# A ternary feed-forward stage with a Hadamard transform: the down product of a tile between the block transforms of later tiles

**Profile.** One profiled execution on the slowest core, in us unless ns is written; L12 is line 12 of the kernel. 1 busy time (PEld: TensorE's weight loads), 2 busy tenths in 40 slices (PEclk: granted clock), 3 DMA queues, 4 the chain that ended last, 5 costly groups with the idle time before them and its releaser, 6 DMA issues. The chain is left out here.

```text
span 1922.3 us, 28607 instructions
## 1 busy us (share of the span) xinstructions
PE 1754.0 (91%) x9993; PEld 1195.8 (62%) x10004; DVE 1143.4 (59%) x2651; ACT 979.6 (51%) x1895; POOL 346.7 (18%) x356
## 2 busy tenths in 40 slices
PE   5899999999999999998688886589999999998998
PEld 3455556875885786686445554456757667576555
DVE  4533247657766665776767786866565565654432
ACT  2211147757656656655666665446566475563110
POOL 1032213004024022211100440820020110200212
PEclk9899999999999999999899998899999999998999
DMA  6044120000000000002200001240000000000210
GB/s 255 12 148 141 36 78 1 1 1 11 1 1 12 1 1 1 1 1 88 90 1 13 2 1 73 94 124 1 1 12 1 11 1 1 1 1 1 75 36 33
DMA packets 21772, 65.60 MB, mean 34 GB/s; under 512 B 2960, under 2 KB 6000, under 8 KB 19200
## 3 DMA queue, kind: packets, MB, share of 16 engines
q1 hardware_dynamic: 21632, 63.79, 9.5%
HBM read 62.43 MB, written 1.34 MB: 33 GB/s over the span
## 5 line engine op out<-in xcount | busy, mean ns | idle before, releaser
L847 PE MATMUL l1x_ps_o<-l1x_probsT,l1x_v 128*128 128x128 f32 x1408 | 178.0, 275 | 0.0
L847 PEld LDWEIGHTS l1x_ps_o<-l1x_probsT,l1x_v 128*128 128x128 f32 x1408 | 167.4, 192 | 1.4 <-issue 1.4
L731 ACT ACTIVATE l1x_probs<-l1x_ps_s,l1x_small 128x640 f32<-128x640 f32 (+1 forms) x128 | 119.9, 937 | 84.4 <-DVE l1x_small L554 83.3
L722 ACT ACTIVATE l1x_probs<-l1x_probs,l1x_small 128x640 f32<-128x640 f32 (+1 forms) x128 | 112.9, 882 | 78.7 <-DVE l1x_small L574 78.4
L552 DVE TENSOR_REDUCE l1x_small<-l1x_ps_s 128x1 f32<-128x640 f32 (+1 forms) x128 | 113.7, 889 | 61.1 <-PE l1x_ps_s L822 60.9
L847 PE MATMUL l3x_ps_o<-l3x_probsT,l3x_v 128*128 128x128 f32 x1024 | 135.6, 275 | 0.0
L819 PE MATMUL l1x_ps_s<-l1x_kT,l1x_qT 128*128 128x512 f32 x256 | 133.0, 601 | 0.2
L819 PE MATMUL l3x_ps_s<-l3x_kT,l3x_qT 128*128 128x512 f32 x256 | 131.0, 593 | 0.0
L722 ACT ACTIVATE l3x_probs<-l3x_probs,l3x_small 128x512 f32<-128x512 f32 x128 | 92.5, 723 | 73.8 <-DVE l3x_small L574 73.8
L2169 ACT ACTIVATE l2x_probs<-l2x_masked,l2x_negmax 128x512 f32<-128x512 f32 x128 | 92.0, 721 | 66.4 <-DVE l2x_negmax L2011 66.1
L847 PEld LDWEIGHTS l3x_ps_o<-l3x_probsT,l3x_v 128*128 128x128 f32 x1024 | 124.6, 192 | 1.9 <-issue 1.4
(11 more groups left out here) (410 smaller groups left out, 3552.2 us busy)
## 6 DMA issues: line engine op xcount, KB each, us to landing
l0f_gate<-l0f_gate_rows SPq DMA_DIRECT2D x32, 256.0 KB
weights<-in_ctxT SPq DMA_DIRECT2D x10, 512.0 KB, 4.1
weights<-in_l0f_d SPq DMA_DIRECT2D x1, 2176.0 KB, 23.6
weights<-in_l0f_g SPq DMA_DIRECT2D x1, 2112.0 KB, 15.4
weights<-in_l0f_u SPq DMA_DIRECT2D x1, 2112.0 KB, 19.9
l0x_ctxT<-in_ctxT SPq DMA_DIRECT2D x4, 512.0 KB, 9.0
l0x_ctx<-in_ctx SPq DMA_DIRECT2D x4, 512.0 KB, 9.7
weights<-in_l1x_wq SPq DMA_DIRECT2D x1, 2048.0 KB, 7.9
```

The source lines that it names most:

```text
L722: nc.scalar.activation(value, value, ACT.Copy, scale=rinv[:, u:u + 1]).then_inc(shares_ready, 1)
L731: nc.scalar.activation(probs[:, x % 3, 0:keys(j)], src, ACT.Exp, bias=negmax[:, u:u + 1], scale=query_rs(u) if rope else -1.0, accum_out=r ...
L847: last = nc.tensor.matmul(ps_o[:, h, :], v[:, k, g * HD:(g + 1) * HD], probsT[:, u % 2, k, :], start=(k == 0), stop=(k == n - 1))
```

**Timings so far.**

| what | value |
| --- | --- |
| time, median of 3 runs | 1931.81 us (1926.17 to 1933.2) |
| profiled execution, own time / its span | 1924.42 us / 1922.3 us |
| first gate product of the stage starts | 1189.19 us |
| last `glu` (L1522) starts | 1229.39 us |
| last row maximum (L1529) starts | 1246.79 us |
| last work of the stage, the row statistics of tile 7, ends | 1269.25 us |
| 1220 to 1230: busy PE / DVE / ACT / POOL | 7.21 / 9.93 / 6.48 / 9.49 of 10 us |
| 1230 to 1240 | 3.94 / 9.32 / 4.12 / 9.32 of 10 us |
| 1248 to 1256 | 4.30 / 4.07 / 4.43 / 3.16 of 8 us, granted clock 0.50 |
| 1256 to 1264 | 7.06 / 7.08 / 3.56 / 2.24 of 8 us, granted clock 0.89 |
| GpSimd, one 128x256 sum or difference | 0.73 us, up to 1.2 us |
| VectorE, 128x512 sum of halves | 0.69 us, up to 1.24 us |
| VectorE, row maximum over 1024 | 1.22 us |
| down product of one tile (8 matmuls of 256 columns) | 1.04 us |

**Computes.**

```python
def act_quant(x):                      # per row, 8 bits
    scale = 128 / clip(max(abs(x)), 1e-5)
    return clip(round(x * scale), -128, 127) / scale
def weight_quant(w):                   # ternary
    scale = 1.0 / clip(mean(abs(w)), 1e-5)
    return clip(round(w * scale), -1, 1) / scale
def fwht(x):                           # Walsh-Hadamard over 1024, divided by sqrt(1024)
    ...
def bitlinear(x, w):   return act_quant(x) @ weight_quant(w).T
def h_bitlinear(x, w): return act_quant(fwht(x)) @ weight_quant(w).T
x = x + h_bitlinear(silu(bitlinear(xn, w_gate)) * bitlinear(xn, w_up), w_down)   # xn = layernorm(x)
```

**Modification.** In the stage with the Hadamard transform, the row factors are worked out tile by tile (`factors`), and rounding, clipping, transposition, down product and addition of a tile are placed in the block loop, which now runs over N + 11 steps. The four PSUM banks of `ps_e` are given out anew: bank 0 takes the transposed blocks, bank 1 the transposed hq and the down product, bank 2 the transform of a tile's first block, bank 3 that of its second. The second block is multiplied by a matrix of 256 columns made from the Hadamard matrix, which makes the first level of sums and differences in TensorE. GpSimd takes over the last level (sums of halves); all rounding is on ScalarE, and so is the copy of every hqT. `row_factors`, `glu`, `silu` and `products` stay as they are.

```diff
             def transpose_h(n):
                 pe.wait_ge(h_ready, n + 1)
-                if n >= 2:
-                    pe.wait_ge(hT_ready, n - 1)
...
+                if n:
+                    pe.wait_ge(hT_ready, n)
                 for k in range(FC // 2):
-                    last = nc.tensor.transpose(ps_e[:, n % 2, k * P:(k + 1) * P], hh[:, t, f * HF + k * P:f * HF + (k + 1) * P], ident[:])
+                    last = nc.tensor.transpose(ps_e[:, 0, k * P:(k + 1) * P], hh[:, t, f * HF + k * P:f * HF + (k + 1) * P], ident[:])
             def transform(n):
                 pe.wait_ge(hT_ready, n + 1)
-                if n >= 2:
-                    pe.wait_ge(had_taken, n - 1)
...
+                if n % 2 == 0:
+                    if t:
+                        pe.wait_ge(had_taken, t)
+                    for k in range(FC // 2):
+                        last = nc.tensor.matmul(ps_e[:, 2, k * P:(k + 1) * P], hT[:, 0, k * P:(k + 1) * P], had[:], start=True, stop=True)
+                else:
+                    if t:
+                        pe.wait_ge(four_added, 3 * t - 1)
+                    for k in range(FC // 2):
+                        last = nc.tensor.matmul(ps_e[:, 3, k // 2 * 2 * P:(k // 2 + 1) * 2 * P], hT[:, 1, k * P:(k + 1) * P],
+                                                had_two[:, k % 2].rearrange("p two d -> p (two d)"), start=(k % 2 == 0), stop=(k % 2 == 1))
...
             def transpose_hq(t):
                 pe.wait_ge(hq_ready, t + 1)
...
+                    if t:
+                        pe.wait_ge(y_added, t)
...
             # TensorE's loop
-            for s in range(N + (4 if hadamard else 0)):
+            for s in range(N + (10 if hadamard else 0)):
                 if s < N:
                     products(s)
...
                     if 1 <= s < N + 1:
                         transpose_h(s - 1)
                     if 3 <= s < N + 3:
                         transform(s - 3)
...
+                    if s >= 10 and s % 2 == 0 and (s - 10) // 2 < T:
+                        transpose_hq((s - 10) // 2)
+                    if s >= 11 and s % 2:
+                        down((s - 11) // 2)
...
             # ScalarE's loop
-            for s in range(N + (5 if hadamard else 2)):
+            for s in range(N + (11 if hadamard else 2)):
                 if s < N:
                     silu(s)
...
+                    if s >= 8 and s % 2 == 0 and (s - 8) // 2 < T:
+                        round_even((s - 8) // 2)
+                    if s >= 11 and s % 2 and (s - 11) // 2 < T:
+                        take_odd((s - 11) // 2)
                     if 2 <= s < N + 2:
                         take_hT(s - 2)
                     if 4 <= s < N + 4:
-                        take_had(s - 4)
+                        (take_half if s % 2 else take_blocks)((s - 4) // 2)
...
             # VectorE's loop
-            for s in range(N + (8 if hadamard else 1)):
+            for s in range(N + (11 if hadamard else 1)):
+                if hadamard and s >= 9 and s % 2 and (s - 9) // 2 < T:
+                    clip((s - 9) // 2)
+                if hadamard and s >= 12 and s % 2 == 0:
+                    dve.wait_ge(dve_chain, chain[0])
+                    add_y((s - 12) // 2)
+                    dve.wait_ge(y_added, (s - 12) // 2 + 1)
+                    take_moments(dve, (s - 12) // 2)
...
                 if s < N:
                     glu(s)
                 if hadamard:
-                    if 5 <= s < N + 5:
-                        add_fours(s - 5)
+                    if s >= 5 and s % 2 and (s - 5) // 2 < T:
+                        both_fours((s - 5) // 2)
+                    if s >= 6 and s % 2 == 0 and (s - 6) // 2 < T:
+                        add_fours((s - 6) // 2)
                     if s >= 7 and s % 2 and (s - 7) // 2 < T:
-                        add_halves((s - 7) // 2)
                         largest((s - 7) // 2)
+                        factors((s - 7) // 2)
...
             # GpSimd's loop, cut
+                for t in range(T + 1):
+                    if t < T:
+                        pool.wait_ge(had_taken, t + 1)
...
+                        nc.gpsimd.tensor_tensor(out[:, :, 0, :], two[:, :, 0, :], two[:, :, 1, :], ALU.add).then_inc(pairs_ready, 1)
+                        nc.gpsimd.tensor_tensor(out[:, :, 1, :], two[:, :, 0, :], two[:, :, 1, :], ALU.subtract).then_inc(pairs_ready, 1)
...
+                    if t:
+                        pool.wait_ge(four_added, 3 * t)
+                        pool.wait_ge(four_subtracted, t)
+                        a, b = fours[:, (t - 1) % 2, 0:HF], fours[:, (t - 1) % 2, HF:FF]
+                        nc.gpsimd.tensor_tensor(hh[:, t - 1, 0:HF], a, b, ALU.add).then_inc(h_turned, 1)
+                        nc.gpsimd.tensor_tensor(hh[:, t - 1, HF:FF], a, b, ALU.subtract).then_inc(h_turned, 1)
```

More of the change, by code:

```diff
@@ L1479, in ternary_feed_forward @@
             hT = sb("hT", [P, 2, HF])
-            blocks = sb("blocks", [P, 2, HF])
-            pairs = sb("pairs", [P, 2, HF])
+            had_two = sb("had_two", [P, 2, 2, P])
+            blocks, pairs = sb("blocks", [P, 2, HF]), sb("pairs", [P, 2, HF])
+            half = sb("half", [P, 2, 2 * P])
             fours = sb("fours", [P, 2, FF])
@@ L1493, in ternary_feed_forward @@
         (xqT_psum, xqT_ready, rows_ready, product_ready, gated_ready, h_ready, square_ready,
[L1494 removed]
+         hT_psum, hT_ready, had_two_ready, had_psum, half_ready, had_taken, pairs_ready, four_added, four_subtracted, h_turned, k_var, k_log, k_ready, sy_ready,
          h_rounded, hq_ready, hqT_psum, hqT_even, hqT_odd, y_ready, y_added) = (
@@ L1497, in ternary_feed_forward @@
                 "xqT_psum", "xqT_ready", "rows_ready", "product_ready", "gated_ready",
-                "h_ready", "square_ready", "hT_psum", "hT_ready", "had_psum", "had_taken", "pairs_ready", "four_added",
-                "four_subtracted", "h_turned", "k_var", "k_log", "k_ready", "sy_ready", "h_rounded", "hq_ready", "hqT_psum",
+                "h_ready", "square_ready", "hT_psum", "hT_ready", "had_two_ready", "had_psum", "half_ready", "had_taken", "pairs_ready", "four_added", "four_subtracted",
+                "h_turned", "k_var", "k_log", "k_ready", "sy_ready", "h_rounded", "hq_ready", "hqT_psum",
                 "hqT_even", "hqT_odd", "y_ready", "y_added"))
@@ L1529, in largest, with add_fours @@
                 link(nc.vector.tensor_reduce(row["hmax"][:, t:t + 1], hh[:, t], AX_X, ALU.max, apply_absolute_value=True))
-            def add_fours(n):
-                t, f = n // 2, n % 2
-                dve.wait_ge(pairs_ready, 2 * (n + 1))
+            def add_fours(t):
+                dve.wait_ge(pairs_ready, 2 * (t + 1))
                 if t >= 2:
                     dve.wait_ge(h_turned, 2 * (t - 1))
-                nc.vector.tensor_tensor(fours[:, t % 2, f * HF:f * HF + 2 * P], pairs[:, n % 2, 0:2 * P], pairs[:, n % 2, 2 * P:4 * P],
-                                        ALU.add).then_inc(four_added, 1)
@@ L1539, in add_halves @@
[L1539 to L1544, removed]
+                nc.vector.tensor_tensor(fours[:, t % 2, 0:2 * P], pairs[:, t % 2, 0:2 * P], pairs[:, t % 2, 2 * P:4 * P], ALU.add).then_inc(four_added, 1)
@@ new lines, in both_fours, with factors @@
+            def both_fours(t):
+                dve.wait_ge(half_ready, t + 1)
+                if t >= 2:
+                    dve.wait_ge(h_turned, 2 * (t - 1))
+                high = ps_e[:, 3, 2 * P:4 * P]
+                into = fours[:, t % 2, HF:FF]
+                nc.vector.tensor_tensor(into[:, 0:2 * P], half[:, t % 2], high, ALU.add).then_inc(four_added, 1)
+                nc.vector.tensor_tensor(into[:, 2 * P:4 * P], half[:, t % 2], high, ALU.subtract).then_inc(four_added, 1)
+            def factors(t):
+                at = slice(t, t + 1)
+                k = row["up"][:, at]
+                after(nc.vector.tensor_scalar, row["fy"][:, at], row["hmax"][:, at], k, 1e-5, ALU.mult, ALU.max)
+                after(nc.vector.tensor_scalar, row["fy"][:, at], row["fy"][:, at], 1.0 / levels, None, ALU.mult)
+                after(nc.vector.reciprocal, row["sy"][:, at], row["fy"][:, at])
+                dve.wait_ge(dve_chain, chain[0])
+                nc.vector.tensor_tensor(row["sy"][:, at], row["sy"][:, at], k, ALU.mult).then_inc(sy_ready, 1)
+                link(nc.vector.tensor_scalar(row["out"][:, at], row["fy"][:, at], wmean[:, 2:3], None, ALU.mult))
@@ L1559, in add_y @@
                 dve.wait_ge(y_ready, t + 1)
-                nc.vector.scalar_tensor_tensor(resid[:, t, :], ps_u[:, t % NU, 0, 0:D], row["out"][:, t:t + 1], resid[:, t, :],
+                y = ps_e[:, 1, 0:D] if hadamard else ps_u[:, t % NU, 0, 0:D]
+                nc.vector.scalar_tensor_tensor(resid[:, t, :], y, row["out"][:, t:t + 1], resid[:, t, :],
                                                ALU.mult, ALU.add).then_inc(y_added, 1)
@@ L1572, in _ @@
```

(120 more changed lines are left out.)

6 lines of the change are left out of this document (1 added, 5 removed).

**Estimate beforehand.** A closed loop over TensorE and ScalarE was to bound the steps: steps 2 to 9 32 us, 10 to 14 29, then a serial drain, stage ending near 1290, 20 us later. Forecast 1952 us, between 1941 and 1964; slower 0.87.

**Outcome.** Change in run time: +1.7%.

The changed kernel takes 1963.23 us (median of 4 runs, 1961.27 to 1966.83) against 1931.72 us before (median of 4): 31.5 us slower by the medians. The ratio worked out from the single runs is 1.0173, 95% interval 1.0152 to 1.0193, which is 29 to 37 us, in the middle 33. The profiled execution took 1966.83 us; its span is 1965.0 us.

A forecast was written before the change was run, and what follows sets the result against it.

The forecast's parts named there:

- a loop over two engines, 3.6 us a step: Block loop: with one PSUM bank, products, sigmoid, copy, transposition and transform run in series, 3.6 us instead of 2.19.
- 4.4 with the wider transform: Block loop: 256 columns in every second transform add some 0.85 us to the 3.6 us step.
- steps 10 to 14 take 29: Late block loop: rounding, copy of hqT, down product and transposition of hq lengthen steps to 6.0 and 5.4 us; 29 us together.
- the drain: End of the stage: stays serial over sums, maximum, factors, rounding and copies, some 9.5 us a tile, about 12 for the last.
- steps 2 to 9: Block loop from products(2) at 1194.1: these steps take 32 us, with the even ones also rounding from step 8 on.
- rival of it: ScalarE's copies come early enough; VectorE sets 6.8 us a tile, stage ends near 1259, 1922 us; faster by over 0.5%: 0.05.
- the expected gain: Stage's end: spreads 21 us of rounding and down product over the steps, but gains only if steps stay short.

**Why the prediction was wrong: the cause held, two terms of its sum were too small.**

**Main cause.** The kernel got 31.5 us slower (1931.7 to 1963.2 us) because of the order of ScalarE's calls over a PSUM buffer cut from two banks to one. The transposition of a block must wait for the copy of the block just before; ScalarE makes that copy behind the sigmoid of the newest products; TensorE issues those products ahead of the transposition. The trace shows TensorE idle 28.7 us in front of the transpositions for that copy. Moving the copy ahead of the sigmoid alone took that idle time to 5.6 us and the kernel to 1947.7 us; putting only that wait into the kernel before took it from 1933.0 to 1946.1 us. Behind it stands a round trip of each tile over GpSimd, VectorE and ScalarE: ScalarE rounds a tile, for which it must wait for the whole chain of GpSimd's sums and VectorE's maximum and factors, before it copies the next blocks for which GpSimd waits. In the changed kernel this trip binds only behind the last products; inside the block loop no rounding waited for its factors. With the copy moved it binds there too (waits of 1.5 to 3.2 us), and with the rounding also put behind the copy of the blocks the kernel took 1934.5 us. What the rounding moved alone would give was not run.

**Right: a loop over two engines, 3.6 us a step.** A step is one round of the block loop, which takes in one block of 512 columns. The prediction said that products, sigmoid, copy, transposition and transform would follow one another in series, 3.6 us, and 4.4 with the wider transform. Measured at full clock in the first steps: 3.73 and 4.6 us. The Trainium skill, in "PSUM — Partial Sum Buffer", section "Summary: rules for kernel authors", says that to read PSUM while a matmul runs one should have the matmul aim at a different bank, and guard banks by semaphores. This case's trace agrees as far as it goes: with two banks the transposition started 0.8 us ahead of the copy of the block before it, with one TensorE stood idle 1.34 us for that copy.

**Wrong: "steps 10 to 14 take 29".** These five steps of the block loop took 34.2 us. Three of them, 11, 13 and 14, took 7.1, 7.2 and 7.65 us, where the prediction had 5.4, 5.4 and 6.0. The term left out is TensorE's clock: the sum took the transposition, transform and down product at full clock, but TensorE by then idled 2.3 to 2.5 us in a row in each of the five steps, and the granted clock of those three steps was 0.76, 0.76 and 0.78. At the lower of its two levels, 1.2 GHz, for the whole or a part of an instruction group, the transposition took 1.09, 0.89 and 1.08 us instead of 0.63, the transform 1.92 and 1.91 instead of 1.06, the wide one 2.98 instead of 1.89, and the down product 1.37 and 1.65 instead of 1.04. Added up that is 4.9 of the 5.2 us. With the copy of hT moved ahead of the sigmoid the block loop was granted 1.00 throughout from step 6 on. So the waits of the loop cost twice, as far as these traces show it: once as idle time, and once in the work behind them. (The prediction's own pieces add up to 6.1 and 5.65 us for a late step, not 6.0 and 5.4, which makes 29.7 us, not 29.)

**Wrong: the drain, "some 9.5 us a tile, then about 12 us for the last".** From the last products to the end of the stage the prediction had 35 us, without saying how that is added up; it was 43.2 us. The last copy of blocks came 10.3 us after the one before, near the 9.5; but from its end to the end of the stage it was 24.6 us, where the prediction had about 12 for the last tile. The last sums of halves did not follow at once: GpSimd idled 3.8 us for a sum on VectorE that stood, in program order, behind the maximum and factors of the tile ahead. And the last two tiles went one after the other at 4.74 us, since TensorE transposes a tile only behind the down product and, with the shared bank, the addition of the tile before it. The granted clock there was 0.50: the transposition of a rounded tile took 1.01 us instead of 0.61 and the down product 1.89 instead of 1.04, so by these rows an estimated 1.25 of the 4.74 us are the clock. Giving y another bank shortened the 4.74 to 3.85 us and the stretch behind the last `glu` by 1.5 us, which no timed run showed. The rest is put down to TensorE's order and its clock; no run isolated either.

**The sum.** Stage predicted 101 us, measured 117: 2 us from steps 2 to 9, 5 from steps 10 to 14, 8 from the drain. The predicted 1952 us is 20 us over before; the measured medians differ by 31.5 us. 1963.2 us lies just under the upper end of the range of 1941 to 1964; the ratio of the single runs, 1.0173, makes it 1965 us, just above, and its interval reaches from 1961 to 1969 us. No term of the sum and no rival of it had a lower clock.

**Where the expected gain went.** The change was to hide 21 us of rounding and down products. But a tile's result is added twelve steps behind its first block, so only two of eight tiles were added before the last products began. The stretch behind the start of the last `glu` (VectorE's product of gate and up) measured 41.4 us against 39.9 before. Before, it held 17.4 us of butterflies up to the last maximum and then the second loop, in which ScalarE and GpSimd took turns in rounding and a tile was added every 1.1 to 2.5 us. After, the six tiles left over go through one chain over four engines, a tile every 4.7 to 10.7 us. Even with both calls moved that stretch was 35.4 us, and the 4.5 us won there are less than the 9.4 us that the fuller steps ahead of it cost (49.6 against 40.2 us).

**What an experiment corrected.** I took the 17.4 us from the last `glu` to the last maximum before for a backlog of GpSimd and VectorE, into which slower steps would sink. With the wait alone in the kernel before they did not: the stretch stayed 17.4 us, and the kernel lost 13 us, not 5 to 9.

**What to carry to other kernels.**

When a ring of PSUM buffers is cut to one, read the two engines' orders as a loop: what does the reader do between the newest input and the copy, and what does the writer do ahead of the write that waits for it? What is found there adds up in series (here 3.73 us a step instead of 2.19), and one moved call can be worth much: here 15.5 of 31.5 us. In this kernel the deep interleaving could pay only for the items that came out before the loop ended: with eight tiles and a lag of twelve half-tile steps, six were still to be added in the drain, and the stretch behind the last `glu` was no shorter than with a plain second loop (41.4 against 39.9 us).

**What the runs showed of the hardware.**

- TensorE's clock fell in the middle of the block loop. Steps 11, 13 and 14 were granted 0.76, 0.76 and 0.78, a mix of its two levels (1.2 and 2.4 GHz), with TensorE idle 2.26, 2.26 and 2.47 us for the copy of hT in them; step 12 was granted 1.00, with an idle time of 2.52 us in it. So the length of that one wait does not tell them apart, and why step 12 kept its clock, these runs don't show. The kernel with y in another bank fell in the same place (granted 0.83 from 1239.5 to 1269.5); with the copy of hT moved ahead of the sigmoid the loop kept 1.00 from 1210 to 1251. In the drain it was 0.50 (1.2 GHz) from 1290.9 to 1310.5, where TensorE stood idle 5.9 us ahead of the first transposition and 0.7 to 2.7 us ahead of the later groups.
- GpSimd's sum of halves over 512 elements took 1.26 us, and 1.64 us at 1294.79, when VectorE's clip (1294.63) ran beside it. With the copy of hT moved, a clip at 1240.70 took 1.22 us instead of 0.69, and GpSimd's pair beside it (1241.33) 1.18 instead of 0.72. Before, VectorE's own sums of halves took 0.69 or up to 1.24 us, the long ones with GpSimd at work on its pairs; but one at 1213.24 took 0.68 with a pair beside it that took 1.21. That the two hold each other up is what these pairs of numbers suggest; no run isolated it.
